# Layer 1's queries computed already turned, from 48 products of 128 columns each, over a bias that ScalarE writes to PSUM

### What does this kernel compute?

```python
# layer 0: x (16,128,512) attends to ctx and itself; 16 heads of 32
h = concatenate([ctx, x], axis=1)
q = x @ q_w + q_b;  kv = h @ kv_w + kv_b
a = softmax(q k^T / 32 + mask) v @ out_w + out_b + x
x = gelu(rmsnorm(a) @ mlp_w1 + mlp_b1) @ mlp_w2 + mlp_b2 + x      # 512 -> 2048 -> 512
# layer 1: 32 query heads of 16 over 8 key/value heads, keys from ctx
q = x @ Wq + bq;  k = ctx @ Wk + bk;  v = ctx @ Wv + bv
o = softmax(q k^T / 4 + mask) v @ Wo + bo + x
out = layernorm(o) * gamma + beta
```

### What does the change do?

The four blocks of `qT` are accumulated directly in one PSUM bank per entry, with the weights as the stationary operand and the turned `y` (128 columns) as the moving one: 48 products for each entry in place of 12 of 512 columns and 4 transposes. The bias is no longer a row added by VectorE: TensorE opens the bank with one product of 512 columns, and ScalarE then overwrites it with the scaled bias, one value for each partition and block. `query_rows`, its bank, and the load of the bias row (256 KB) are gone. All waits go through `news`, which leaves out a wait that its engine has already made for the same or a higher value. The orders of steps of all engines, the banks, the landing buffers and the share of splits by engine are new over the whole kernel.

```diff
+        def news(eng, semaphore, value):
+            old = waited.get((eng.engine, semaphore), 0)
+            waited[eng.engine, semaphore] = max(old, value)
+            return old < value
...
         def wait_full(eng, name):
-            eng.wait_ge(full[BANK[name]], BEFORE[name] + 1)
+            if news(eng, full[BANK[name]], BEFORE[name] + 1):
+                eng.wait_ge(full[BANK[name]], BEFORE[name] + 1)
...
+                def seed_query(e):
+                    if news(act, columns_loaded, 16):
+                        act.wait_ge(columns_loaded, 16)
+                    wait_step(act, ("open", "qT", e))
+                    count("seeded", ("qT", e))
+                    act.activation(bank(("qT", e))[:, :].rearrange("p (c r) -> p c r", c=KC),
+                                   column(BQ1, KC).unsqueeze(2).broadcast_to([P, KC, R]), ACT.Copy,
+                                   scale=float(DH1) ** -0.5).then_inc(seeded, 1)
...
                 def query1(e, q):
                     if q == 0:
-                        wait_free(("Q1", e))
+                        if news(pe, seeded, place("seeded", ("qT", e))):
+                            pe.wait_ge(seeded, place("seeded", ("qT", e)))
                         wait_rounded(pe, "yT", e)
                     else:
                         wait_drained(pe, ("yT", e))
                     for a, b in (PASSES[:1], PASSES[1:])[q]:
                         for k in every:
                             u = ("Qa", "Qb")[k // 2]
-                            if b == 0:
+                            if a == 0:
                                 wait_rounded(pe, "w", u)
                             else:
                                 wait_rest(pe, "w", u)
-                            mm = pe.matmul(bank(("Q1", e))[:, :], hT[a][:, k, N + e * R:N + (e + 1) * R], by_rows(u)[b][:, k % 2, :],
-                                           start=(a, b, k) == (0, 0, 0), stop=(a, b, k) == (*PASSES[-1], KC - 1))
+                            for c in every:
+                                mm = pe.matmul(bank(("qT", e))[:, c * R:(c + 1) * R], by_rows(u)[a][:, k % 2, c * P:(c + 1) * P],
+                                               hT[b][:, k, N + e * R:N + (e + 1) * R],
+                                               start=False, stop=(a, b, k, c) == (*PASSES[-1], KC - 1, KC - 1))
...
-                turn("qT", 0, q_rows[:, 0, :], ("Q1", 0))
-                down(13, 1)
-                down(12, 1)
-                down(5, 1)
                 scores(4)
+                open_bank("qT", 1)
                 turn("yT", 1, y[:, 1, :], ("A", 1))
+                open_bank("OP1", 0)
+                query1(1, 0)
                 scores(5)
-                query1(1, 0)
-                probs(4, 2)
                 query1(1, 1)
-                probs(5, 2)
-                turn("qT", 1, q_rows[:, 1, :], ("Q1", 1))
```

More of the change, by code:

```diff
@@ L127 @@
     "passed": [
[L128 to L131, removed]
@@ L132 @@
-        ("down", 10, 0), ("down", 11, 0), ("down", 15, 0), ("down", 5, 0), ("down", 4, 0), ("down", 12, 0), ("down", 13, 0),
-        ("down", 6, 1), ("down", 4, 1), ("down", 14, 1), ("down", 11, 1), ("down", 15, 1), ("down", 10, 1), ("down", 13, 1),
-        ("down", 12, 1), ("open", "OP1", 0), ("output", "OP1", 0), ("open", "OP1", 1), ("output", "OP1", 1),
+        ("key pass", 1, 2), ("query pass", 0, 2), ("value half", 0, 1), ("value half", 1, 1), ("value half", 1, 0),
+        ("value half", 0, 0), ("open", "OP", 0), ("open", "OP", 1), ("output", "OP", 0), ("output", "OP", 1), ("down", 0, 1),
@@ new lines @@
+        ("down", 0, 0), ("down", 2, 1), ("down", 1, 1), ("down", 1, 0), ("down", 8, 0), ("down", 3, 0), ("down", 8, 1),
+        ("down", 2, 0), ("down", 9, 0), ("down", 9, 1), ("down", 5, 0), ("down", 5, 1), ("down", 15, 0), ("down", 3, 1),
+        ("down", 4, 0), ("down", 10, 0), ("down", 13, 0), ("down", 6, 0), ("down", 12, 0), ("down", 7, 0), ("down", 6, 1),
+        ("down", 7, 1), ("down", 14, 0), ("down", 12, 1), ("down", 15, 1), ("open", "qT", 0), ("down", 13, 1), ("down", 11, 1),
+        ("down", 10, 1), ("down", 4, 1), ("open", "qT", 1), ("open", "OP1", 0), ("output", "OP1", 0), ("open", "OP1", 1),
@@ L174 @@
     "rec_ready": [
-        0, 2, 1, 3, 4, 5, 7, 6,
+        0, 2, 1, 3, 4, 5, 6, 7,
     ],
     "wide_ready": [
-        0, 2, 1, 3, 4, 5, 7, 6,
+        0, 2, 1, 3, 4, 5, 6, 7,
     ],
     "resid0_ready": [
-        1, 0,
+        0, 1,
     ],
@@ L375, in wait_landed @@
             at = list(RAW_OF).index(u)
-            eng.wait_ge(raw_loaded[RAW_OF[u]], 16 * sum(RAW_OF[v] == RAW_OF[u] for v in list(RAW_OF)[:at + 1]))
+            if news(eng, raw_loaded[RAW_OF[u]], 16 * sum(RAW_OF[v] == RAW_OF[u] for v in list(RAW_OF)[:at + 1])):
+                eng.wait_ge(raw_loaded[RAW_OF[u]], 16 * sum(RAW_OF[v] == RAW_OF[u] for v in list(RAW_OF)[:at + 1]))
         def wait_room(eng, u):
@@ L471, in load_x_rows @@
                     sp.dma_start(x_rows[:, :, :], x_in).then_inc(x_rows_loaded, 16)
-                def load_query1_bias():
-                    for e in range(E):
-                        for kind in range(2):
-                            wait_drained(sp, ("V0", e, kind))
-                    load_row("bq1", bq1_row, bq1_loaded)
                 def load_late_rows():
@@ L566, in residual0 @@
                 def residual0(e):
-                    pool.wait_ge(x_rows_loaded, 16)
-                    pool.wait_ge(bo0_loaded, 16)
+                    if news(pool, x_rows_loaded, 16):
+                        pool.wait_ge(x_rows_loaded, 16)
+                    if news(pool, bo0_loaded, 16):
+                        pool.wait_ge(bo0_loaded, 16)
                     count("resid0_ready", e)
@@ L642, in _ @@
                 weights_hi("C1")
-                inputs_hi(2)
-                inputs_hi(3)
-                weights_lo("V0")
-                weights_lo("V1")
-                residual0(1)
+                weights_hi("C2")
+                weights_hi("C3")
+                weights_hi("Q0")
+                weights_lo("O1")
+                weights_hi("KV1")
+                weights_lo("KV1")
+                weights_hi("U0")
+                weights_lo("U0")
                 residual0(0)
-                weights_hi("KV1")
@@ L662, in _ @@
-                attended_lo(1)
-                attended_hi(3)
+                attended_hi(0)
+                attended_lo(0)
                 root(0, 0)
                 root(0, 1)
-                residual_mlp(0)
-                weights_hi("U2")
-                weights_hi("U6")
-                weights_hi("D7")
-                weights_hi("D5")
-                weights_hi("Qa")
-                shift(4, 1)
+                weights_hi("D0")
+                weights_lo("D0")
+                weights_hi("D5")
@@ L673, in _ @@
+                weights_hi("U7")
+                weights_hi("D7")
+                residual_mlp(1)
+                weights_lo("D7")
+                residual_mlp(0)
+                weights_hi("Oa")
+                weights_lo("Oa")
+                residual1(1)
+                residual1(0)
+                shift(4, 3)
+                shift(4, 1)
+                shift(5, 3)
+                shift(5, 1)
+                widen(4)
+                shift(6, 1)
+                shift(6, 3)
                 weights_lo("Ob")
-                shift(4, 3)
@@ L851, in _ @@
                 key_hi(3)
-                query_hi(3)
-                query_hi(2)
+                weights_hi("V1")
                 query_hi(1)
                 query_hi(0)
+                query_hi(3)
+                key_hi(2)
+                query_hi(2)
                 weights_hi("O1")
+                exp(2, 1)
+                exp(2, 0)
+                exp(2, 2)
+                exp(2, 3)
                 exp(0, 0)
@@ L859, in _ @@
                 exp(0, 3)
-                exp(2, 3)
                 exp(0, 2)
-                exp(2, 1)
-                exp(2, 2)
-                copy_probs(0, 3)
-                exp(1, 3)
-                exp(2, 0)
-                exp(1, 0)
-                exp(1, 2)
-                copy_probs(2, 1)
-                exp(1, 1)
-                copy_probs(2, 0)
+                exp(1, 2)
+                exp(1, 1)
+                weights_hi("O0")
+                exp(1, 3)
+                exp(1, 0)
@@ L872, in _ @@
+                copy_probs(0, 3)
+                copy_probs(0, 1)
+                exp(3, 1)
+                copy_probs(2, 3)
+                copy_probs(0, 2)
+                exp(3, 3)
+                exp(3, 2)
+                copy_probs(1, 0)
                 exp(3, 0)
+                inverse(1)
                 copy_probs(1, 3)
-                exp(3, 2)
-                exp(3, 3)
-                copy_probs(1, 2)
-                exp(3, 1)
                 copy_probs(1, 1)
-                weights_hi("D0")
+                seed("OP", 0)
@@ L880, in _ @@
```

(444 more changed lines are left out.)

311 lines of the change are left out of this document (150 added, 161 removed), and 78 rows, old and new, of tables (FILLS, FREED_BY, ORDER, PR_OF).

### Where does the old version spend its time?

One profiled execution on the slowest core, in us unless ns is written; L12 is line 12 of the kernel. 1 busy time (PEld: TensorE's weight loads), 2 busy tenths in 40 slices (PEclk: granted clock), 3 DMA queues, 4 the chain that ended last, 5 costly groups with the idle time before them and its releaser, 6 DMA issues.

```text
span 151.9 us, 3344 instructions; the slowest of 8 cores (148.9 to 151.9 us)
## 1 busy us (share of the span) xinstructions
PE 139.6 (92%) x1109; PEld 115.9 (76%) x1109; DVE 104.8 (69%) x334; ACT 91.2 (60%) x238; POOL 57.6 (38%) x73
## 2 busy tenths in 40 slices
PE   6799999999999999899999999999998967989970
PEld 5478899686788878799998888987885855568660
DVE  0354635999986767498965467682526999998784
ACT  3133758398997872792855702421358999999610
POOL 4131394704948451800002305000000979884611
PEclk9999999999999999999999999999999999999998
DMA  4799999900350441608997445860000000000011
GB/s 123 213 310 334 337 303 369 245 36 2 129 151 0 142 142 16 260 8 264 262 287 284 147 133 148 185 264 0 2 4 0 0 0 6 0 0 4 0 69 69
DMA packets 6495, 19.94 MB, mean 131 GB/s; under 512 B 720, under 2 KB 1360, under 8 KB 6480
## 3 DMA queue, kind: packets, MB, share of 16 engines
q1 hardware_dynamic: 6480, 19.74, 41.9%
HBM read 19.22 MB, written 0.52 MB: 130 GB/s over the span
## 4 chain that ended last, share of the span: by engine, by line
PE 76%; DVE 9%; ACT 4%; DMA 3%; POOL 2%; issue 2%; DVEq 0%; POOLq 0%; SPq 0%
PE bank L1586 15%; PE bank L1599 15%; PE bank L1545 8%; PE bank L1365 7%; PE bank L1454 6%; PE bank L1414 6%; DVE pr L1023 5%; PE bank L1441 4%; DMA raw<-units 3%; PE bank L1481 3%; PE bank L1392 3%; ACT pr L735 2%; PE bank L1619 2%; POOL pr L637 1%; PE bank L1488 1%
## 5 line engine op out<-in xcount | busy, mean ns | idle before, releaser
L735 ACT ACTIVATE pr<-pr,nmax 128x256 f32<-128x256 f32 (+1 forms) x64 | 28.3, 450 | 2.7 <-DVE nmax L1023 2.7
L1023 DVE CUSTOM_DVE_ANT_0 pr<-bank,madd 128x128 f32<-128x128 f32 (+1 forms) x96 | 26.0, 329 | 1.6 <-PE bank L1441 1.2
L1454 PE MATMUL bank<-columns_sb,pr 128*128 128x128 f32 x128 | 17.5, 276 | 1.5 <-ACT pr L735 0.9
L1454 PEld LDWEIGHTS bank<-columns_sb,pr 128*128 128x128 f32 x128 | 14.4, 140 | 4.3 <-ACT pr L735 1.1
L637 POOL TENSOR_TENSOR pr<-pr,nmax 128x512 f32<-128x512 f32 x8 | 8.3, 1041 | 24.2 <-DVE nmax L1023 24.2
L821 ACT ACTIVATE pr<-bank,columns_sb 128x256 f32<-128x256 f32 x16 | 7.3, 469 | 13.8 <-PE bank L1586 12.5
L1586 PE MATMUL bank<-QThi,between 128*128 128x256 f32 x80 | 15.0, 283 | 0.0
L1586 PEld LDWEIGHTS bank<-QThi,between 128*128 128x128 f32 x80 | 12.7, 191 | 0.2 <-issue 0.2
L735 ACT ACTIVATION_READ_ACCUMULATOR pr<-pr,nmax 128x1 f32 x64 | 12.4, 194 | 0.0
L757 ACT ACTIVATE pT<-bank 128x512 f32<-128x512 f32 x21 | 11.8, 597 | 1.0 <-PE bank L1454 1.0
L1586 PE MATMUL bank<-QTlo,between 128*128 128x256 f32 x40 | 11.3, 282 | 0.0
(11 more groups left out here) (262 smaller groups left out, 416.1 us busy)
## 6 DMA issues: line engine op xcount, KB each, us to landing
raw<-units SPq DMA_DIRECT2D x30, 512.0 KB, 6.2
late_rows<-rows SPq DMA_DIRECT2D x1, 768.0 KB, 7.5
raw<-units SPq DMA_DIRECT2D x2, 256.0 KB, 4.2
bv_row<-rows SPq DMA_DIRECT2D x2, 256.0 KB, 6.5
x_rows_sb<-x_rows SPq DMA_DIRECT2D x1, 512.0 KB, 7.1
bo_row<-rows SPq DMA_DIRECT2D x1, 256.0 KB, 7.1
w_row<-rows SPq DMA_DIRECT2D x1, 256.0 KB, 7.4
b_row<-rows SPq DMA_DIRECT2D x1, 256.0 KB, 9.6
```

Source lines behind the costliest of these rows:

```text
L735: last = act.activation(part, part, ACT.Exp, bias=least, scale=-1.0, accum_out=den[:, n, at:at + 1])
L1023: last = dve.tensor_tensor_reduce(pr[:, PR_OF[(n, j)], cols], bank(("S", n, j))[:, cols], madd[:, entry(n), :], -scale, FAR, ALU.add, ALU. ...
L1454: mm = pe.transpose(bank(("P", n, j))[:, i * P:(i + 1) * P], pr[:, PR_OF[(n, j)], i * P:(i + 1) * P], ident)
```

### How long did it take before?

| what | value |
|---|---|
| time, median of 3 | 152.75 us (152.49 to 152.84) |
| the profiled execution: its own time / span of its slowest core | 154.07 / 151.9 us |
| spans of the 8 cores | 148.9 to 151.9 us |
| busy TensorE / VectorE / ScalarE / GpSimd | 139.6 / 104.8 / 91.2 / 57.6 us |
| chain that ended last, by engine | PE 76%, DVE 9%, ACT 4%, DMA 3%, POOL 2%, issue 2% |
| TensorE busy in 100 to 112 us / 112 to 128 us | 12.00 of 12 / 13.22 of 16 us |

### Faster or slower?

Change in run time: +3.8%.

The changed kernel took 158.18 us (median of 4 runs, 157.68 to 159.33) against 152.62 us (151.8 to 152.84): ratio 1.038, 95% interval 1.033 to 1.044, that is 5.6 us slower. The ratio and its interval leave out one execution of the changed kernel (157.95 us), in which the cores of one die show a lower clock than those of the other. The profiled execution took 158.40 us; its cores' spans are 153.9 to 156.6 us, against 148.9 to 151.9 us before.

A forecast was written before the change was run, and what follows sets the result against it. The prediction took TensorE as the bound where the change acts. From 152.75 us it added 2.5 and 0.7 us for the queries and subtracted 1.0 (shorter path) and 1.2 (waits, orders): 153.8 us, range 150.6 to 156.8 us.

The forecast's parts named there:

- Weight loads set the pace of the short products: In layer 1's new query products: each 128-column product needs its own weight load, so it takes 0.11 to 0.12 us.
- TensorE gains 5.1 us of work: On TensorE: 11.0 us of short products plus 0.46 us of opening products, against 6.4 us removed.
- the 109 ns of a load: Estimated load of 128 weight columns, from loads of 32 columns (109 ns) and 128 (191 ns): 96 columns cost 82 ns.
- Entry 0's half: Entry 0's share of TensorE's added query work, where TensorE never idles: counts in full, +2.5 us.
- Entry 1's half: Entry 1's share of TensorE's added query work: mostly fills 2.8 us of idle time, counted as +0.7 us.
- The shorter way from y: On the path from y to the scores: VectorE's bias pass and the turn behind it leave, about -1 us.
- Fewer waits and new orders together: Over the chain: they recover perhaps 1.2 us of the 3 us that it shows as issue.
- The prediction's case for a faster kernel: Query products: loads hide, short products take 0.06 us, TensorE loses about 0.2 us of work; 150.8 us; chance of faster 0.40.

### Why the prediction had the direction right and the size wrong

The prediction was 153.8 us with a range up to 156.8 us; measured were 158.2 us, against 152.6 us before. The main cause of the loss is one that it did not have: the new orders gave GpSimd three pieces of work (two additions of 128 x 512 and a split of 128 x 1024) at the moment when VectorE had to split the GELU outputs. VectorE's operations there took 2.05, 1.39 and 2.58 us in place of 1.22, 0.29 and 0.42; ScalarE's next GELU waited for them, TensorE ran dry for 2.0 us, its clock fell in five of eight profiled cores, and 36 products took 6.07 us in place of 4.3. With those three pieces moved elsewhere, and nothing else changed, the kernel took 155.56 us, ratio 1.017 to the kernel before in place of 1.038: 3.3 us of the 5.6. The three were moved together, so which of them weighs most is not known. That time lies inside the range, 1.8 us above the forecast. The direction was right for the reason given, the longer query products, but they are behind the smaller part of the loss.

- Weight loads set the pace of the short products at 0.11 to 0.12 us, and TensorE gains 5.1 us of work. Right in its sizes. 48 products took 5.46 us, 0.114 us each; twice that and two opening products of 0.23 us, less the 6.4 us of the old form, are 5.0 us. With 64 in place of 128 moving columns 16 of them still took 1.94 us (1.98 with 128), so the moving columns do not set it; that the load does was not tested by itself. The working behind the 109 ns of a load was partly lucky: it set a load of 32 columns of fp32 (109 ns) against one of 128 columns of fp32r (191 ns), while in the same trace a load of 128 columns of fp32 took 140 ns, by which 96 columns would cost 31 ns and not 82. The Trainium skill, "TensorE: Matmul & The Clock Gate", section "LDWEIGHTS (loading the stationary operand)", gives a load in ns as the number of weight columns over 1.2, whatever the number of rows; for 128 columns that makes 107 ns, an estimate from the page. The trace comes near it, with 114 ns from one product to the next.
- Entry 0's half counts in full, 2.5 us. Right. With GpSimd's pieces moved, the way from the first up product to layer 1's first scores was 51.8 us against 49.1 before the change, on the same core: 2.7 us.
- Entry 1's half mostly fills idle time and costs 0.7 us. Right within what can be read: from layer 1's first scores to the last 24 output products it is 29.5 us against 29.0.
- The shorter way from y (the residual sum that the queries are made from) to the scores gives 1 us back. Wrong. In the first of these two stretches nothing is given back (2.7 us lost for 2.5 us of added work). The account of it is argued and not tested: the down products of entry 1 had filled that way already (TensorE was busy 12.00 of 12 us), so a shorter one had no idle time to end. The prediction had counted the stretch as bound by TensorE in one term, and as bound by the latency in another.
- Fewer waits and new orders together give 1.2 us. The step that failed. The waits alone fit: with the left-out waits made again, the span of the median core, which was 155.1 to 155.7 us, became 156.4 to 157.3 us. The orders were taken for a gain without looking at what they put side by side, and on core 0 they cost 3.8 us in the down products, 2.0 us of them idle and 1.75 us slow products. What they put side by side could be read from the whole diff: D7's low part passes from VectorE to GpSimd, and the additions for the MLP's residual go behind D7's high part.
- What is left with GpSimd's pieces moved, 1.7% or 2.6 us, agrees in size with the queries' 2.7 + 0.5 us; on core 0 the span is 152.5 us against 149.2. It is not shown as their price for the whole chip: with the old queries put back as well, the time was 154.98 us, ratio 1.017 (1.006 to 1.028), though the four cores whose clock held came down to 149.2 to 151.5 us, within the spans of before the change. Why the clock fell in the other four cores of that kernel, two of them during layer 0's attention, stays open. The left-out waits, worth about 1.5 us, are in that kernel too, and its four cores are still no shorter than before; so the new orders seem to cost something outside the down products as well, which was not traced.
- The prediction's case for a faster kernel, 150.8 us, was mis-added: 152.75 - 0.2 - 1.0 - 1.2 is 150.35 us, below the range that it gave. Nothing measured came near it.

VectorE and GpSimd hold each other up in these traces: a cast of 128 x 256 took 0.29 us when GpSimd was idle and 1.39 us when it was adding, and that addition of 128 x 512 on GpSimd, 1.27 us in the kernel before, took 2.26 us here. The Trainium skill, "SBUF — State Buffer", section "Who interferes with whom", says that the two share one pair of ports under an exclusive lock, and that a VectorE instruction with two SBUF inputs contends with a GpSimd instruction that reads SBUF. By that rule the 2.58 us for 0.42 us of work are a wait for GpSimd's instruction of 2.42 us, and the trace agrees: the operation ended 0.3 us after it. The cast has one SBUF input, so that it was held up rests on the trace alone.

### What carries over to other kernels?

When orders change over a whole kernel, look first at the pairs that they put side by side on VectorE and GpSimd: 4 us of stretched VectorE work on the way to TensorE cost 3.3 us here, more than the 2.6 us that were left for the change in the algorithm. A product with few moving columns is not priced by them: with 128 weight columns it cost 0.114 to 0.12 us here whether 64 or 128 columns moved, and four such products (0.46 us) replace one of 0.23 us. A shorter latency was worth nothing in a stretch where TensorE was busy throughout; count such a stretch by work or by latency, not by both.

### What did the runs show of the hardware that was not expected?

- A VectorE operation beside GpSimd's was not slowed in proportion but held up: 0.29 us became 1.39 and 0.42 us became 2.58, beside GpSimd instructions of 2.26 and 2.42 us. The first of these two took 1.27 us in the kernel before, so GpSimd was held up as well.
- TensorE's clock fell to its lower level (1.2 GHz) while the engine was busy without a gap: with 64 moving columns in each query product it fell in all eight cores, and on core 0 TensorE was busy 4.00 of 4 us before it. With 128 columns in the same products it held in this stretch on the same core. With the new queries alone in the old orders, 20 products of 128 columns went in 4 us at the lower level, against 37 at the full one (2.4 GHz).
- After 2.0 us without work TensorE's clock was at the lower level for about 3 us in five of eight cores and held in the other three, in one execution of the changed kernel.
